# The first microseconds of a projection: three maxima taken across the partitions in one crossing, and another order of parts

### What is the reference?

```python
# x, ctx_1024: (8, 1024, 512) float32; all projection weights (512, 512)
x = x + xattn(_layernorm(x), ctx_1024, ctx_1024, Wq, bq, Wk, bk, Wv, bv, Wo, bo)
x = x + ffn(_layernorm(x), W_in, b_in, W_out, b_out)

# in xattn
qh = _split_heads(q @ Wq + bq, B)
kh = _split_heads(k @ Wk + bk, B)
vh = _split_heads(v @ Wv + bv, B)
logits = einsum('bhqd,bhkd->bhqk', qh, kh) / sqrt(32) + log(tril * 1e-09 + 1e-09)
out = einsum('bhqk,bhkd->bhqd', softmax(logits), vh)     # then merged and @ Wo + bo
```

### What was edited?

The maxima of Wq, Wv and the first context tile go into three columns of one tile, `first_tops`, and cross the partitions together (crossing 2, three columns; crossings 0 and 1 are no longer made, and their semaphore counts are added up front). VectorE then makes the scales of both weights and of the context in a row, then the low parts of x, Wq, Wv and the context. ScalarE makes the high parts of x ahead of those of Wq, and those of the context right behind those of Wv, ahead of the first chunk. In the first chunk the context's reduction, crossing, scale and parts and Wv's low part fall away, as they are made before it.

```diff
@@ -120,7 +120,7 @@
         w_hi, w_lo = m.sb("w_hi", [P, 3, KD, D], F16), m.sb("w_lo", [P, 3, KD, D], F16)
         highs = [w_hi[:, o, :, :] for o in range(3)] + [wo_hi[:, :, :]]
         lows = [w_lo[:, o, :, :] for o in range(3)] + [wo_lo[:, :, :]]
-        ident16, ones = m.sb("ident16", [P, P], F16), m.sb("ones", [2, P])
+        ident16, ones = m.sb("ident16", [P, P], F16), m.sb("ones", [3, P])
         bias_q, bias_k, bias_v = m.sb("bq", [P, G]), m.sb("bk", [P, G]), m.sb("bv", [P, D])
         xn, cx = m.sb("x", [P, 2, CT, D]), m.sb("ctx", [P, 2, KD, CH])
         x_hi, x_lo = (m.sb(n, [P, KD, CH], F16) for n in ("x_hi", "x_lo"))
@@ -129,7 +129,8 @@
         stats, mv = m.sb("stats", [P, CT, 6]), m.sb("mv", [P, CT, 2])
         std, rstd, shift, eps = m.sb("std", [P, CT]), m.sb("rstd", [P, CT]), m.sb("shift", [P, CT]), m.sb("eps", [P, 1])
         w_top, w_scale, q_factor = m.sb("w_top", [P, 4]), m.sb("w_scale", [P, 4]), m.sb("q_factor", [P, 1])
-        tops, c_top, sc = m.sb("tops", [2, 3]), m.sb("c_top", [P, 1]), m.sb("sc", [P, 2, 4])
+        first_tops = m.sb("first_tops", [P, 3])
+        tops, c_top, sc = m.sb("tops", [3, 4]), m.sb("c_top", [P, 1]), m.sb("sc", [P, 2, 4])
         wi, wt = m.sb("wi", [P, 2, D]), m.sb("wt", [P, 2, D])
         wi_int, row = m.sb("wi_int", [P, 2, D], F16), m.sb("row", [P, 4])
         high = m.sb("high", [P, 6])
@@ -255,9 +256,9 @@
                 dve.wait_ge(s_top, index * 2 + 1)
                 dve.tensor_scalar(tops[0:n, 1:1 + n], ident[0:n, 0:n], tops[0:n, 0:1], None, ALU.mult).then_inc(s_top, 1)
 
-            def weight_top(slot, turn, column):
+            def weight_top(slot, turn, out):
                 dve.wait_ge(s_w[slot], turn * 16 + 16)
-                dve.tensor_reduce(w_top[:, column:column + 1], w32[:, slot, :, :], axis=AX.XY, op=ALU.max,
+                dve.tensor_reduce(out, w32[:, slot, :, :], axis=AX.XY, op=ALU.max,
                                   apply_absolute_value=True).then_inc(s_wtop, 1)
 
             def weight_scales(index, n, which):
@@ -293,9 +294,9 @@
                     dve.wait_ge(s_xhi, n * KD + k + 1)
                     dve.scalar_tensor_tensor(x_lo[:, k, :], tr[:, k, :], LN_SCALE, x_hi[:, k, :], ALU.mult, ALU.subtract).then_inc(s_xlo, 1)
 
-            def ctx_top(n, c):
+            def ctx_top(n, c, out=c_top[:, :]):
                 dve.wait_ge(s_c[c], (n - c) * 8 + 16)
-                dve.tensor_reduce(c_top[:, :], cx[:, c, :, :], axis=AX.XY, op=ALU.max, apply_absolute_value=True).then_inc(s_ctop, 1)
+                dve.tensor_reduce(out, cx[:, c, :, :], axis=AX.XY, op=ALU.max, apply_absolute_value=True).then_inc(s_ctop, 1)
 
             def ctx_scale(n, c, first):
                 dve.wait_ge(s_pe0, past(n) * 2 + 2 if not first else 2 * 2 + 2)
@@ -306,7 +307,7 @@
                     ins.then_inc(s_cs, 1)
                     dve.wait_ge(s_cs, n * 5 + done[0])
 
-                power_scales(dve, ctx_link, sc[:, c, 0:1], sc[:, c, 1:2], spread[:, P:P + 1])
+                power_scales(dve, ctx_link, sc[:, c, 0:1], sc[:, c, 1:2], spread[:, P + 2:P + 3] if first else spread[:, P:P + 1])
                 which = slice(2, 3) if first else slice(1, 3)
                 dve.tensor_scalar(sc[:, c, which.start + 1:which.stop + 1], w_inv[:, which], sc[:, c, 1:2], None, ALU.mult).then_inc(s_cs, 1)
 
@@ -352,6 +353,7 @@
                 quantise_tile(dve, wt[:, c, :], wout16[:, bass.ds(n, 1), :].rearrange("p a d -> p (a d)"), wout_high[:, bass.ds(n, 1)],
                               row[:, 2:3], row[:, 3:4], s_step, n * 14 + 7, s_wo)
 
+            dve.sem_inc(s_top, 4)
             dve.sem_inc(s_shift, 1)
             dve.sem_inc(s_high, 1)
             dve.sem_inc(s_km, 1)
@@ -361,29 +363,25 @@
             dve.wait_ge(s_init, 3)
             statistics(0, 0)
             shifts(0)
-            weight_top(0, 0, 0)
+            weight_top(0, 0, first_tops[:, 0:1])
+            weight_top(1, 0, first_tops[:, 1:2])
+            ctx_top(0, 0, first_tops[:, 2:3])
             dve.wait_ge(s_k0, 16)
-            top_down(0, 1)
-            weight_scales(0, 1, slice(0, 1))
-            dve.tensor_scalar(q_factor[:, :], w_inv[:, 0:1], 1 / LN_SCALE, None, ALU.mult).then_inc(s_ws, 1)
-            weight_top(1, 0, 1)
-            top_down(1, 1)
-            weight_scales(1, 1, slice(2, 3))
-            dve.sem_inc(s_ws, 1)
+            top_down(2, 3)
+            weight_scales(2, 2, slice(0, 3, 2))
+            dve.tensor_scalar(q_factor[:, :], w_inv[:, 0:1], 1 / LN_SCALE, None, ALU.mult).then_inc(s_ws, 2)
+            ctx_scale(0, 0, True)
+            x_low(0)
             low_weights(0, 0, 1)
-            x_low(0)
+            low_weights(2, 1, 2)
+            ctx_low(0, 0)
 
             def chunk(n, c, i, first, last):
                 if first:
                     statistics(1, 1)
-                    ctx_top(0, 0)
                     shifts(1)
-                    top_down(2, 1)
-                    low_weights(2, 1, 2)
-                    ctx_scale(0, 0, True)
-                    weight_top(0, 1, 2)
-                    ctx_low(0, 0)
-                    weight_top(1, 1, 3)
+                    weight_top(0, 1, w_top[:, 2:3])
+                    weight_top(1, 1, w_top[:, 3:4])
                     dve.wait_ge(s_k1, 4 * 16)
                     values(0, 0, 0, 0)
                     top_down(3, 2)
@@ -489,9 +487,10 @@
 
             deviation(0)
             normalise(0, 0)
+            x_high(0)
             high_weights(0, 0, 1)
-            x_high(0)
             high_weights(2, 1, 2)
+            ctx_high(0, 0)
             act.wait_ge(s_k1, 4 * 16)
 
             def chunk(n, c, i, first, last):
@@ -504,7 +503,6 @@
                     deviation(1)
                     for g in range(1, G):
                         queries(0, 0, 0, g)
-                    ctx_high(0, 0)
                     normalise(1, 1)
                     high_weights(1, 0, 3)
                     high_weights(3, 1, 3)
@@ -582,13 +580,11 @@
             pe.wait_ge(s_k0, 16)
             pe.wait_ge(s_init, 3)
             transposes(0, 0)
-            pe.wait_ge(s_wtop, 1)
-            top_across(0, w_top[:, 0:1], 1)
-            top_back(0, 1)
-            pe.wait_ge(s_ws, 1)
+            pe.sem_inc(s_pe0, 4)
             pe.wait_ge(s_wtop, 2)
-            top_across(1, w_top[:, 1:2], 1)
-            top_back(1, 1)
+            pe.wait_ge(s_ctop, 1)
+            top_across(2, first_tops[:, :], 3)
+            top_back(2, 3)
             pe.wait_ge(s_parts, 1)
 
             def chunk(n, c, i, first, last):
@@ -596,11 +592,6 @@
                 if first:
                     for g in range(G):
                         queries(0, g)
-                        if g == 2:
-                            pe.wait_ge(s_ctop, 1)
-                            pe.wait_ge(s_ws, 2)
-                            top_across(2, c_top[:, :], 1)
-                    top_back(2, 1)
                     pe.wait_ge(s_parts, 2)
                     pe.wait_ge(s_clo, 1)
                     for t in range(CT):
```

### Where does the old version spend its time?

One profiled execution on the slowest core, in us unless ns is written; L12 is line 12 of the kernel. 1 busy time (PEld: TensorE's weight loads), 2 busy tenths in 40 slices (PEclk: granted clock), 3 DMA queues, 4 the chain that ended last, 5 costly groups with the idle time before them and its releaser, 6 DMA issues. The chain is left out here.

```text
span 3563.3 us, 54833 instructions
## 1 busy us (share of the span) xinstructions
PE 3407.3 (96%) x19242; PEld 1385.6 (39%) x19242; DVE 2514.6 (71%) x4052; ACT 2145.6 (60%) x2523; POOL 1651.1 (46%) x808
## 2 busy tenths in 40 slices
PE   6999997999999999999999999979879999799999
PEld 3444443333333333333333333324434444344444
DVE  6777776777777777777777777737754454477775
ACT  3444442577777777777677777655645555566664
POOL 0000001588787887887887887876631111000000
PEclk9999998899999999999999999999989999899999
DMA  5454544232332332322323323128754544566553
GB/s 199 156 179 160 176 154 124 73 90 62 89 89 68 89 83 71 92 74 80 91 66 88 89 62 90 52 90 311 282 202 182 200 188 187 234 244 241 228 212 118
DMA packets 218566, 495.52 MB, mean 139 GB/s; under 512 B 46290, under 2 KB 79954, under 8 KB 191578
## 3 DMA queue, kind: packets, MB, share of 16 engines
q1 hardware_dynamic: 205328, 442.84, 37.2%
q10 hardware_dynamic: 13056, 50.33, 3.7%
HBM read 256.09 MB, written 186.67 MB: 124 GB/s over the span
## 5 line engine op out<-in xcount | busy, mean ns | idle before, releaser
L911 DVE TENSOR_REDUCE p_half_max<-p_scores 128x1 f32<-128x512 f32 x2048 | 1286.6, 684 | 364.5 <-PE p_scores L1037 349.6
L878 POOL TENSOR_TENSOR p_pair_sum<-p_probT 128x1024 f32<-128x1024 f32 x512 | 1205.4, 2362 | 342.9 <-ACT p_probT L1004 342.7
L1004 ACT ACTIVATE p_probT<-p_scoresT 128x1024 f32<-128x1024 f32 x1024 | 1007.2, 1022 | 321.9 <-PE p_scoresT L1059 215.5
L1037 PE MATMUL p_scores<-p_kq 96*128 96x512 f16 x2048 | 699.7, 387 | 10.2 <-DMA p_kq<-p_hi_lo 10.0
L1056 PE MATMUL p_scoresT<-p_kq 106*128 106x512 f16 x2048 | 640.7, 379 | 7.3 <-ACT p_probT L1004 7.2
L1065 PE MATMUL p_acc<-p_probT,p_v 128*32 128x512 f32 x4112 | 506.7, 599 | 0.0
L1037 PEld LDWEIGHTS p_scores<-p_kq 96*128 96x128 f16 x2048 | 190.4, 97 | 583.9 <-DVE p_half_max L911 339.1
L1518 PE MATMUL p_acc<-p_hi,all_win 128*128 128x512 f16 x1024 | 389.9, 381 | 12.5 <-POOL p_lo L1423 12.5
L1518 PE MATMUL p_acc<-p_lo,all_win 128*128 128x512 f16 x1024 | 389.7, 381 | 0.0
L1469 DVE TENSOR_REDUCE p_high<-p_g 128x1 f32<-128x2048 f32 x64 | 146.3, 2286 | 247.1 <-ACT p_g L1500 247.1
L1500 ACT ACTIVATE p_g<-p_acc,p_b_in,p_alpha 128x512 f32<-128x512 f32 x256 | 193.6, 776 | 174.4 <-PE p_acc L1518 174.3
(11 more groups left out here) (193 smaller groups left out, 4305.9 us busy)
## 6 DMA issues: line engine op xcount, KB each, us to landing
h_s<-p_g SPq DMA_DIRECT2D x64, 1024.0 KB, 3.9
p_h<-h_s SPq DMA_DIRECT2D x64, 1024.0 KB, 8.1
p_kq<-p_hi_lo SPq DMA_DIRECT2D x384, 128.0 KB, 2.4
p_x<-x SPq DMA_DIRECT2D x34, 1024.0 KB, 6.6
p_oT<-oT_s SPq DMA_DIRECT2D x36, 512.0 KB, 4.5
p_raw<-xnT_s SPq DMA_DIRECT2D x17, 1024.0 KB, 6.8
end_recip<-recip_s SPq DMA_DIRECT2D x65, 256.0 KB
p_ctx<-ctxT SPq DMA_DIRECT2D x16, 1024.0 KB, 6.9
```

Source lines behind the costliest of these rows:

```text
L878: pool.tensor_tensor(pair_sum[:, p, j:j + 2, :], probT[:, p % 2, j:j + 2, 0, :], probT[:, p % 2, j:j + 2, 1, :], ALU.add).then_inc(s_pre, 2)
L911: dve.tensor_reduce(half_max[:, par, j * 4 + n // 2, n % 2:n % 2 + 1], scores[:, u % 3, :], axis=AX.X, op=ALU.max, negate=True).then_inc(s ...
L1004: act.activation(probT[:, p % 2, j, :, :], scoresT[:, j % 2, :, :], ACT.Exp).then_inc(s_exp, 1)
L1037: pe.matmul(scores[:, u % 3, :], kq[par][0:QK, 1, j, (blk % 2 * 4 + qt) * P:(blk % 2 * 4 + qt + 1) * P], kq[par][0:QK, 0, j, half * CH:(ha ...
```

### How fast was the old version?

| | before |
|---|---|
| median of three runs | 3562.25 us (3560.02 to 3565.07) |
| profiled execution | 3565.28 us, span 3563.3 us |
| TensorE matmul (PE) busy over the span | 3407.3 us, 96% |
| VectorE (DVE) busy | 2514.6 us, 71% |
| ScalarE (ACT) busy | 2145.6 us, 60% |
| PE busy in 0 to 30 us | 5.40 us |
| PE busy in 30 to 50 us | 13.84 us |
| PE busy in 50 to 75 us | 25.00 us |
| PE busy in 75 to 100 us | 18.89 us |
| PE busy in 100 to 140 us | 40.00 us |

### What was predicted before the run?

In the first 50 us TensorE was taken to wait for parts made in series on VectorE and ScalarE. Gains of 3.8 + 5.6 + 2.1, about 11.5 us, gave 3550.5 us, range 3546.5 to 3556.

### Did it help?

Change in run time: -0.33%.

The kernel with the change took 3551.55 us (median of 7 runs, 3549.11 to 3553.14), the kernel before beside it 3564.13 us (7 runs, 3560.02 to 3565.34). The ratio is 0.9967, with a 95% interval of 0.9955 to 0.9978: 12.6 us or 0.35% faster by the medians.

What follows compares the result with a forecast made beforehand.

Steps and rivals of the forecast that it cites:

- The start: Before the first query product: one crossing of three maxima lets that product start near 26.8 us, 3.8 us sooner.
- The pause: Between queries and values on TensorE: the idle 5.56 us vanishes, as the low parts follow by about 31.5 us.
- The clock: Value products behind the pause: TensorE keeps its full clock; the slow stretch of 3 to 5 us costs 1.7 to 2.5 us.
- The second chunk: TensorE's wait of 6.11 us there stays, set by an unbroken VectorE run that moves forward with TensorE.
- the way to no gain: Reordered chunk-0 VectorE work or a late weight load holds the second-chunk wait in place; about 3563 us; within 0.2%: 0.12.
- 3.8 + 5.6 + 2.1: Gains in us from the earlier first product, the vanished pause and the full clock behind it, about 11.5 us.
- The first two terms: First query product 3.8 us sooner, and the idle 5.6 us between queries and values gone.
- The third: The full clock kept on the value products, counted as 2.1 us.

### Why was the prediction right, and where a term was off?

**The main cause.** The kernel went from 3564.13 to 3551.55 us because TensorE, which does the products and sets the length of the projection, gets its first work sooner and has no pause behind it. Counted from VectorE's first weight reduction, the first query product comes at 15.1 us instead of 19.05 us (3.9 us), as the maxima of both weights and of the context cross the partitions once, where two weight crossings came one behind the other. And the pause of 5.56 us between queries and values is gone, because the context's low part is ready at 30.8 us, 8 us before the queries end. With the pause went the low clock behind it, 2.9 us in this pair of traces. At the end of a 6.11 us wait in the second chunk TensorE is 12.56 us ahead (85.82 us before, 73.26 us after), at the first maximum of the attention scores 13.0 us, and the medians differ by 12.6 us. That these agree so closely is partly luck: the profiled execution before had a longer low-clock stretch than three other traces with such a pause, and without that excess of 1.4 us the lead would be an estimated 11.2 us.

**The start.** The forecast was that the second weight's reduction, crossing and scales leave the path, some 4.8 us, and that the context's scale comes on it for about 1 us, so that the first product starts near 26.8 us. It started at 26.36 us. Both terms were shown apart: with the context taken back into the chunk the first product came at 25.29 us, 0.9 us earlier by the count from the first reduction, and with the old crossings and only the new order of parts it stayed at 29.86 us and the time at 3563.37 us (ratio 1.0002, 0.9992 to 1.0012). So the crossing is what moves the start, and the order without it gives nothing. Beside it the order does give a part: with the whole change but the old order the first product was 1.0 us later in the trace, so that 2.9 of the 3.9 us were left. That kernel took 3551.39 us, and so the times don't resolve this 1.0 us.

**The pause.** The forecast was that 5.6 us of idle time between queries and values vanish. They did. With the context's reduction, crossing, scale and parts put back into the chunk, the 5.56 us were back and the kernel took 3559.46 us. With the context's low part alone moved later on VectorE, behind a wait of 4.45 us for the load of Wo, 5.28 us were back and it took 3557.33 us, 5.8 us above the whole change. This is the larger of the two gains. What held the context's scale up was the crossing back, which TensorE made only behind its last query product. No run moved that crossing back alone to an earlier place, so it isn't shown how much of the pause would go without the merging.

**The clock.** The forecast put the slow stretch behind the pause at 3 to 5 us and its cost at 1.7 to 2.5 us. The mechanism was right and the size was off. In the trace of before, the very one that the forecast was made from, the products took 0.63 us instead of 0.38 us for 5.7 us, at a granted clock of 0.50, and the value stretch cost 13.74 us against 10.88 us at 1.00 after, 2.9 us. In three other traces with nearly the same pause (the context taken back, its low part late, the order alone) the slow stretch was 2.9 us long and cost 1.4 to 1.5 us. Products added in the pause of the old kernel, so that TensorE had next to no idle time, removed it: the first value product took 0.38 us, and the granted clock was 1.00. In three traces of four the clock's share was thus nearer 1.5 us.

The Trainium skill, page "TensorE: Matmul & The Clock Gate", section "What's actually happening", says that the default state is throttled and that activity releases the throttle. The filled pause agrees: the values ran at the full clock from their first product on. The same page, section "Wait — 56ns, not 53.3ns?", gives 215.7 ns from start to start of a product of 512 columns at the full clock and 426.7 ns at the low one; the traces agree, with 0.22 us (39.72 to 39.94 us after, granted clock 1.00) and 0.43 us (50.09 to 50.52 us before, granted clock 0.50).

**The second chunk.** The forecast was that a 6.11 us wait there stays as it is, since an unbroken run of VectorE work that sets it moves forward with TensorE. It stayed at 6.11 us in the kernel after. The run of VectorE work that ends in the awaited value, with no gap over 0.2 us, lasted from 69.83 to 97.12 us before and from 56.98 to 84.26 us after: 27.3 us both times. The wait was 6.11 us again with the context's low part late, though all before it was 5.9 us later: a saving or a loss at the start passes it whole. The forecast named, as the way to no gain, a late weight load that would hold VectorE back. Such a wait did arise, 2.24 us for Wo. It cost TensorE nothing that shows, as the maximum of Wo is needed only behind the first quarter of the value products, at 41.3 us: the value stretch took 10.88 us with it and also in the kernel with the old order of parts, where VectorE didn't wait for Wo. The same way to no gain had a slower clock behind the second chunk's wait. The products there were slow for 3.76 us after and 4.63 us before, so this didn't come either.

**The sum.** 3.8 + 5.6 + 2.1 gave 11.5 us, and 12.6 and 11.9 us were measured in two sets of runs, with intervals of some 4 to 5 us to either side. The first two terms are carried by runs that undo them. The third is shown in the traces, and the kernel with the filled pause (3562.51 us against 3563.12 us, ratio 0.9998, 0.9988 to 1.0007) doesn't resolve it in the time.

### What carries over to other kernels?

When several independent values need the same short chain through two engines and back, send them through it together, even if one of them is needed later: the wait for the crossing is paid once. Here the context's scale put 0.9 us on the start and let a pause of 5.56 us go. Then ask of each pause of the busiest engine which single instruction ends it, and whether that instruction could run while the engine still has work; here one VectorE instruction of 2.34 us in another place, behind a wait of 4.45 us for a load, cost a kernel of 3552 us another 5.8 us. The price of a place in an engine's order is that of all that stands ahead of it. And check that an early saving reaches the end by a later mark that both traces have, as here the end of the 6.11 us wait of the second chunk.

### What did the runs show of the hardware?

Pauses of nearly the same length were followed by stretches at a granted clock of 0.50 (the lower level, 1.2 GHz) of quite different length: 5.7 us once (pause 5.56 us) and 2.9 us three times (pauses of 5.28 to 5.57 us). After the first query product, which follows 5.7 to 8.0 us of idle time in all eight traces, the products were slow for 3.0 to 5.1 us, and behind the second chunk's wait, 6.1 us long in all eight, for 3.0 to 4.7 us. So a single trace doesn't give the price of a pause; here it was 1.4 to 1.5 us in three traces and 2.9 us in one. The clock's share of a difference between two traces must be taken apart from the idle time before it is called the effect of a change.

Behind the first query product the profile's column for the granted clock can mislead. The products took some 0.6 us there in every trace, but the column says 1.00 for that slow stretch in four traces, the one of the kernel before among them, and 0.50 in the other four. Here are the kernel before and, behind it, the one with the order of parts alone changed (stretch in us, its length, busy time and instructions of TensorE's matmuls, its weight loads, VectorE, ScalarE and GpSimd, granted clock, DMA share, GB/s):

```profile
30.61:33.97 3.36, 3.36 (x8) 1.13 (x9) 3.18 (x9) 0.00 (x0) 0.00 (x0) 1.00 1.02 384
...
29.86:34.94 5.08, 5.08 (x13) 1.79 (x14) 4.88 (x9) 0.00 (x0) 0.00 (x0) 0.50 0.68 246
```

The length of one product, 0.38 us or 0.63 us in this stream, is the surer sign.
